# Grouped routing, gates in logarithms, one recurrence loop, delayed down products, and results added where they belong

**Profile.** How to read it: one execution, slowest core, us unless ns; L and a number is a source line. 1 busy time by engine, 2 the same in 40 slices (tenths; PEclk the granted TensorE clock), 3 DMA queues, 4 the chain that set the end, 5 groups by cost and what they waited for, 6 DMA issues and landing times.

```text
span 1454.8 us, 62393 instructions
## 1 busy us (share of the span) xinstructions
PE 1195.0 (82%) x26180; PEld 857.1 (59%) x26180; DVE 694.1 (48%) x1803; ACT 490.4 (34%) x1775; POOL 510.3 (35%) x390
## 2 busy tenths in 40 slices
PE   8999999899999987998674737742989888988970
PEld 4666666566666654444342313631779888988970
DVE  2333333223333324554999996521454455455437
ACT  2443444223333334443322222100344444435430
POOL 1111111300000001551777775675034454444440
PEclk9999999969999998999987877965999999889885
DMA  1111111213420042772000000322013223313109
GB/s 44 51 38 37 53 38 37 87 59 111 145 72 7 9 96 61 153 157 67 0 1 0 0 0 0 115 72 93 0 53 115 96 92 117 127 62 112 66 26 346
DMA packets 89028, 102.45 MB, mean 70 GB/s; under 512 B 9967, under 2 KB 70534, under 8 KB 88978
## 3 DMA queue, kind: packets, MB, share of 16 engines
q1 hardware_dynamic: 82066, 88.62, 20.7%
q0 software_dynamic: 6912, 13.14, 2.6%
HBM read 65.23 MB, written 42.28 MB: 74 GB/s over the span
## 4 chain that ended last, share of the span: by engine, by line
PE 61%; DVE 17%; issue 8%; DMA 4%; another core or an unknown queue 4%; ACT 3%; SPq 2%; POOL 1%; DVEq 0%; ACTq 0%; POOLq 0%
PE ps L541 12%; PE ps L782 10%; PE ps L521 8%; PE ps L524 8%; PE ps L504 8%; PE ps L793 5%; DVE eact_lo L1266 4%; DMA arena<-k_pad 3%; PE ps L689 2%; DVE arena L1145 2%; PE ps L703 2%; DVE arena L1137 2%; PE ps L592 1%; DVE arena L1143 1%
## 5 line engine op out<-in xcount | busy, mean ns | idle before, releaser
L1064 DVE STREAM_TRANSPOSE zt<-ps 128x32 f32<-128x32 f32 x1024 | 160.6, 195 | 375.5 <-PE ps L541 375.5
L823 ACT ACTIVATE hring<-zt 128x8 f32<-128x8 f32 x1024 | 158.5, 200 | 352.7 <-DVE zt L1064 352.5
L541 PE MATMUL ps<-wh,hring 128*8 128x64 f32 x8192 | 216.3, 223 | 8.6 <-issue 7.5
L521 PE MATMUL ps<-wx,xst 128*8 128x64 f32 x8192 | 213.3, 222 | 6.6 <-issue 6.4
L504 PE MATMUL ps<-zero 128*128 128x256 bf16 (+2 forms) x600 | 169.8, 285 | 3.6 <-DVE ps L1038 3.6
L541 PEld LDWEIGHTS ps<-wh,hring 128*8 128x8 f32 x8192 | 119.7, 88 | 73.9 <-issue 11.7
L364 POOL TENSOR_TENSOR big<-hring,zero 128x128 f32 (+1 forms) x64 | 29.0, 454 | 375.3 <-ACT hring L823 375.3
L524 PE MATMUL ps<-brow,tri 1*8 1x64 f32 x4096 | 151.8, 218 | 0.0
L521 PEld LDWEIGHTS ps<-wx,xst 128*8 128x8 f32 x8192 | 143.3, 91 | 9.3 <-issue 8.5
L473 POOL TENSOR_TENSOR ew_lo<-arena,ew_hi 128x2176 fp32r<-128x2176 f32 x16 | 77.9, 4871 | 151.3 <-issue 84.6
L782 PE MATMUL ps<-xgT_hi,ew_hi 128*128 128x320 f32 (+1 forms) x384 | 119.0, 310 | 2.4 <-issue 1.5
(11 more groups left out here) (156 smaller groups left out, 2132.8 us busy)
## 6 DMA issues: line engine op xcount, KB each, us to landing
arena<-k_pad SPq DMA_DIRECT2D x64, 256.0 KB, 6.7
slots_in<-mid SPq DMA_DIRECT2D x16, 642.5 KB, 6.5
mid<-slots_in SPq DMA_DIRECT2D x16, 642.5 KB, 4.3
results<-zero SPq DMA_DIRECT2D x16, 512.0 KB, 3.2
arena<-in_ex_down SPq DMA_DIRECT2D x16, 384.0 KB
arena<-in_ex_gate SPq DMA_DIRECT2D x16, 352.0 KB
arena<-in_ex_up SPq DMA_DIRECT2D x16, 352.0 KB
xst<-in_x_steps SPq DMA_DIRECT2D x64, 64.0 KB, 1.8
```

The lines of the kernel that those rows point to most:

```text
L521: nc.tensor.matmul(sums_at(bank, t)[Q * j:Q * j + B], xst[:, bank, k, t], wx[:, k, j * W:(j + 1) * W], start=t < 2 and k == 0, stop=False, ...
L541: last = nc.tensor.matmul(sums_at(bank, t)[Q * j:Q * j + B], hring[:, (n - 1) % (2 * G), k], wh[:, k, j * W:(j + 1) * W], start=False, sto ...
L823: nc.scalar.activation(hring[:, n, k], zt[:, n % 2, k * Q:k * Q + B], ACT.Tanh).then_inc(s_h, 1)
L1064: nc.vector.transpose(zt[:, n % 2, k * Q:(k + 1) * Q], sums_at(bank, t)[:, k * Q:(k + 1) * Q]).then_inc(s_zt, 1)
```

**Starting point.**

- time, median of 3: 1457.25 us
- profiled execution: 1456.74 us
- its span: 1454.8 us
- TensorE busy: 1195.0 us, 82%
- TensorE weight loads: 857.1 us
- VectorE busy: 694.1 us, 48%
- ScalarE busy: 490.4 us
- GpSimd busy: 510.3 us, 35%
- mean granted TensorE clock: 0.899

**Computes.**

```python
def rec(x, h0, Wx, Wh, b):                      # B=8, S=512, D=256
    h_t = tanh(x_t @ Wx + b + h_(t-1) @ Wh)     # 512 steps in series
def attn(u, A_log, D, C_re, log_dt):            # long convolution per channel
    K[m, t] = sum_n C_re[m, n] * exp(-exp(A_log[n]) * exp(log_dt[m]) * t)     # 64 states
    return causal_conv(u, K) + u * D
def gates(x, h0, W_f, b_f, W_i, b_i, W_h, b_h):
    f, i = sigmoid(x @ W_f.T + b_f), sigmoid(x @ W_i.T + b_i)
    s = f + i + 1e-8
    log_cum = cumsum(log(f / s + 1e-8), axis=1)
    scaling = exp(log_cum[last] - log_cum[previous step])
    return cumsum(scaling * (i / s) * (x @ W_h.T + b_h), axis=1) + exp(log_cum) * h0
def ffn(x):                                     # shared MLP and 16 experts, top 2, capacity 640
    probs = softmax(x @ router_w + router_b); vals, idx = top_k(probs, 2); vals /= sum(vals) + 1e-9
    pos = place of the pair (token, k) in the queue of its expert, dropped at 640 and over
    return x + mlp(x, shared weights) + sum_k vals_k * within_k * mlp(x, weights of expert idx_k)
    # mlp(h, wg, wu, wd) = (silu(h @ wg) * (h @ wu)) @ wd, F = 352
x = x + attn(rec(x, cond))
out = x + ffn(gates(x, cond))
```

**Modification.**

- The recurrence, on all engines, is one loop of 32 iterations, each with the kernel of 2 channel groups; it was 16 iterations with 4 groups and 16 without. The token loads and the blank slots go into its first 16 iterations.
- The convolution loses its zero products. Its decays are computed by ScalarE alone, with a scale of each partition, where GpSimd made the arguments.
- The gates work with logarithms on four half batches at a time: no reciprocal, and sums in place of running products. GpSimd has no part in them, and the loop over batches is written out.
- Routing runs in four groups of 8 token rows, three of them between the gates of later batches. A group's 16 scatters follow it. Each row carries its destination and its weight.
- The down products of an expert come after the next expert's gate and up products. VectorE computes the low parts of the weights, where GpSimd did.
- Results are scaled on the way out of PSUM and scattered into `out` by a DMA that adds, onto the sums stored there before. The `results` tensor, its zeroing, its reading back and the last sums are gone.

```diff
+            with sp.Fori(0, PIECES) as i:
+                ahead(i, 0)
+                sp.dma_start(xtok[:, bass.ds(i * (R // PIECES), R // PIECES)], x_tok[:, bass.ds(i * (R // PIECES), R // PIECES)]).then_inc(s_x, 16)
+                ahead(i, 1)
+                sp.dma_start(slots_in[bass.ds(i * CAP, CAP)].rearrange("(p t) d -> p (t d)", p=P), blank.rearrange("p t d -> p (t d)")).then_inc(s_zf, 16)
+                kernel_home(i)
+            ahead(PIECES, 0)
             for dst, src in late:
                 sp.dma_start(dst[:], src).then_inc(s_late, 16)
-
-            sp.wait_ge(s_kst, 16 + 16 * CG * NCH)
+            ahead(PIECES, 1)
+            kernel_home(PIECES)
+
...
-            with pool.Fori(0, NCH - 1) as i:
+            with pool.Fori(0, IT) as i:
                 keep(i, 0)
                 pool.wait_ge(s_zero, 1)
                 pool.wait_ge(s_kmm, i + 1)
-                decay_args(0, i + 1, s_kq)
+                kernel_args(i + 1)
                 keep(i, 1)
...
                 power_args(z, s + 2)
-                pool.wait_ge(s_zero, 1)
-                pool.wait_ge(s_qmm, 2 * s + 2)
-                decay_args(z, s + 2, s_qa)
...
-            def gate_products(n, b, z):
-                v = lambda m: gbuf[:, z, m]
-                started = not isinstance(n, int)
-                pool.wait_ge(s_zero, 1)
-                pool.wait_ge(s_r, n + 1)
-                pool.tensor_tensor(v(4), v(0), v(2), ALU.mult).then_inc(s_ap, 1)
-                if started:
-                    pool.wait_ge(s_zero, 1)
-                    pool.wait_ge(s_cs, n - 1)
-                pool.tensor_tensor(v(5), v(1), v(2), ALU.mult).then_inc(s_ip, 1)
-                pool.wait_ge(s_zero, 1)
-                pool.wait_ge(s_ip, n + 1)
-                pool.wait_ge(s_fic, 3 * n + 3)
-                pool.tensor_tensor(v(5), v(5), v(3), ALU.mult).then_inc(s_new, 1)
-                if started:
-                    hidden_sum(n - 2, b - 1, z)
-                if started or n == 1:
-                    scaled_new(n - 1, 1 - z)
...
             pool.wait_ge(s_zf, 16 * NE)
-            pool.wait_ge(s_idx, 1)
-            pool.wait_ge(s_late, LATE)
-            for k in range(K):
-                if k >= 1:
-                    pool.wait_ge(s_sc, 16 * R * k)
-                pool.tensor_copy(hid_tok[:, :, D], rows_to[:, k]).then_inc(s_rows, 1)
-                pool.wait_ge(s_rows, k + 1)
-                for r in range(R):
-                    pool.indirect_dma_start(out=slots_in[:, :], out_offset=bass.IndirectOffsetOnAxis(ap=idx[:, k, r:r + 1], axis=0),
-                                            in_=hid_tok[:, r, :], in_offset=None, bounds_check=NE * CAP - 1, oob_is_err=False).then_inc(s_sc, 16)
-
...
+            def rows_of(i, z):
                 pool.wait_ge(s_xg[z], 16 * i + 16)
-                if not first:
...
                 pool.tensor_copy(dest[:, z], xg[:, z, :, D]).then_inc(s_dest, 1)
-                if more:
-                    weights_lo(i + z, 1 - z, not (first and z == 0))
+
+            def results_home(i, z):
                 pool.wait_ge(s_dest, 2 * i + z + 1)
+                if i + z > 0:
+                    pool.wait_ge(s_yst[1 - z], 16 * CT * (i + z))
                 for t in range(CT):
                     pool.wait_ge(s_eev, 10 * i + 5 * z + t + 1)
                     pool.wait_ge(s_zero, 1)
-                    pool.indirect_dma_start(out=results[:, :], out_offset=bass.IndirectOffsetOnAxis(ap=dest[:, z, t:t + 1], axis=0),
-                                            in_=yo[:, z, t], in_offset=None, bounds_check=K * N - 1, oob_is_err=False).then_inc(s_yst[z], 16)
-            pool.wait_ge(s_yz, 16 * NCH)
-            weights_lo(0, 0, False)
+                    pool.indirect_dma_start(out=out[:, :], out_offset=bass.IndirectOffsetOnAxis(ap=dest[:, z, t:t + 1], axis=0),
+                                            in_=yo[:, z, t], in_offset=None, bounds_check=N + CAP - 1, oob_is_err=True, compute_op=ALU.add).then_inc(s_yst[z], 16)
...
-                    keep_up(FILL if more else 512)
-            IT = S // G // 2
-            with pe.Fori(0, NCH) as i:
+                    keep_up(FILL)
+            with pe.Fori(0, IT) as i:
                 for bank in range(2):
-                    steps(i, bank, True, True)
-            with pe.Fori(NCH, IT - 1) as i:
-                for bank in range(2):
-                    steps(i, bank, True, False)
-            for bank in range(2):
-                steps(IT - 1, bank, bank == 0, False)
...
                                                 start=g % 2 == 0, stop=False, skip_group_check=True, tile_position=(0, Q * j))
-                    if g < CG - 1:
-                        keep_up(128)
                 last.then_inc(s_tmm, 1)
-                keep_up(128)
 
...
+            def gate_up(i, z, first):
                 pe.wait_ge(s_xev, 6 * i + 3 * z + 3)
-                pe.wait_ge(s_wlo, 2 * i + z + 1)
+                pe.wait_ge(s_wlg, 2 * i + z + 1)
                 for m in range(6):
                     hf, f = m // 3, m % 3
...
+            def down(i, z, first, turn=None):
+                pe.wait_ge(s_wld, 2 * i + z + 1)
                 for t in range(CT):
                     pe.wait_ge(s_elo, 12 * i + 6 * z + (3 if (t + 1) * P <= HALF else 6))
                     if not (first and t < 2):
                         pe.wait_ge(s_eev, 10 * i + 5 * z + t - 1)
                     for f, (f0, fw) in enumerate(FT):
-                        for p, (a, w) in enumerate(((eact_hi, ew_hi[:, z]), (eact_hi, ew_lo[z]), (eact_lo, ew_hi[:, z]))):
+                        for p, (a, w) in enumerate(((eact_hi[z], ew_hi[:, z]), (eact_hi[z], ew_lo[z]), (eact_lo[z], ew_hi[:, z]))):
                             last = nc.tensor.matmul(ps[:, 4 + (z + t) % 2, 0:D], a[0:fw, f, t * P:(t + 1) * P], down_of(w)[0:fw, f], start=f == 0 and p == 0, stop=f == 2 and p == 2)
                     last.then_inc(s_edn, 1)
-                    if more and t == 2:
-                        inputs_turned(i + z, 1 - z, (2,))
+                    if turn is not None and t == 2:
+                        inputs_turned(*turn, (2,))
+
+            def expert(i, z, first, second, more):
+                gate_up(i, z, first)
+                if more:
+                    inputs_turned(*one_on(i, z), (0, 1))
+                if first:
+                    inputs_turned(*one_on(i, z), (2,))
+                else:
+                    down(*one_back(i, z), second, one_on(i, z) if more else None)
             inputs_turned(0, 0, (2,))
...
             def decays(s, z):
-                act.wait_ge(s_qa, s + 1)
-                nc.scalar.activation(qx[:, z], qx[:, z], ACT.Exp, scale=-1.0).then_inc(s_qe, 1)
+                act.wait_ge(s_dta, 1)
+                act.wait_ge(s_const, LOADED)
+                for g in range(CG):
+                    for h in range(NH):
+                        last = nc.scalar.activation(qx[:, z, NH * g + h], iota_t[:], ACT.Exp, scale=dta_q[:, bass.ds(CG * s + g, 1), h])
+                last.then_inc(s_qe, 1)
...
+            def gates(n):
+                t, z = n % NT, n % C
+                act.wait_ge(s_fmm, n + 1)
+                if n >= NT:
+                    act.wait_ge(s_hid, n - NT + 1)
+                for q in range(2):
+                    nc.scalar.activation(gbuf[:, t, q], ps[:, gate_bank(t, q), :], ACT.Sigmoid, bias=gb[:, q, z:z + 1]).then_inc(s_fi, 1)
+
+            def logarithms(n):
+                t = n % NT
+                act.wait_ge(s_sa, n + 1)
+                nc.scalar.activation(gbuf[:, t, 0], gbuf[:, t, 0], ACT.Ln, bias=consts[:, 6:7])
+                nc.scalar.activation(gbuf[:, t, 2], gbuf[:, t, 2], ACT.Ln, bias=consts[:, 5:6]).then_inc(s_ln, 1)
+
+            def exponentials(n):
+                t = n % NT
+                act.wait_ge(s_dif, n + 1)
+                for m in (3, 0):
+                    nc.scalar.activation(gbuf[:, t, m], gbuf[:, t, m], ACT.Exp).then_inc(s_ex, 1)
...
-            def sums(n, z):
-                dve.wait_ge(s_w, n + 1)
-                nc.vector.tensor_tensor_scan(gbuf[:, z, 7], gbuf[:, z, 5], zeros, 0.0, ALU.add, ALU.add).then_inc(s_cs, 1)
-
-            def divide(n, z):
-                v = lambda m: gbuf[:, z, m]
-                dve.wait_ge(s_fic, 3 * n + 2)
-                link(nc.vector.scalar_tensor_tensor(v(2), v(0), EPS, v(1), ALU.add, ALU.add))
-                nc.vector.reciprocal(v(2), v(2)).then_inc(s_r, 1)
-
-            def products(n, b, z):
-                v = lambda m: gbuf[:, z, m]
-                dve.wait_ge(s_ap, n + 1)
-                link(nc.vector.tensor_scalar(v(4), v(4), EPS, None, ALU.add))
...
+            def gate_sums(n):
+                t = n % NT
+                dve.wait_ge(s_fi, 2 * n + 2)
+                link(nc.vector.tensor_tensor(gbuf[:, t, 2], gbuf[:, t, 0], gbuf[:, t, 1], ALU.add))
```

(153 more changed lines are left out.)

754 lines of the change are left out of this document (345 added, 409 removed).

**Forecast.** Different engines were taken to bound different stages, such as the series of steps in the recurrence and VectorE in the gates. Sum: 1457 - 17 - 8 - 18 - 65 - 33 - 38 = 1278 us, between 1230 and 1335 in 8 cases of 10.

**Outcome.** Faster: a run takes 14.8% less time than it did.

The kernel after takes 1240.26 us (median of ten runs, 1236.57 to 1265.07) and the kernel before 1458.26 us on the same chips (1442.54 to 1471.85): a ratio of 0.8524, with a 95% interval of 0.8488 to 0.856. Three of the ten runs after fell in a slower state, and the ratio leaves them out.

The account below looks back on a forecast made before the run.

Parts of the forecast that it names:

- One recurrence loop, -17 us: Recurrence: one loop removes the hole of low clock and few matmuls where the second loop began, -17 us.
- Convolution, -8: Convolution: loses its zero products but stays near the pace of its Toeplitz reads, -8 us.
- Gates, -18, with 8.3 us a half batch: Gates, bound by VectorE: 8.3 us a half batch from 11.8; stage about 155 us from 173, -18.
- The long wait taken for instructions fetched while scatters hold the queues, -65: Routing and shared MLP: VectorE's 41.70 us wait taken for instruction fetching during scatters; -65 of some 200 us.
- No moved wait: Gates: part of the long wait was to move there, beside three of four scatter groups; no separate size given.
- Experts, 19.5 us each, -33: Experts: 19.5 us each from 21.6, down products delayed, transposes and a lower clock allowed for; -33 us.
- Last sums and reading back, -38: End of the kernel: the last sums, 11.57 us of them VectorE's, go with the reading back; -38 us.
- The feared case, scatters that wait from expert to expert, 1490 us: Experts: adding scatters wait for each other, 33 us an expert, about 1490 us whole; any slower outcome given 0.03.

**Why the prediction was right in its total and wrong in its steps.**

No one part carries the gain. Of 232 us between the traces, routing and shared MLP gave 79, the experts 61 and the gates 36. The two largest causes that the runs separate are close in size, and in both GpSimd's work held up another engine. The first is how the scatters were sent: late and in unbroken runs of 32, beside which TensorE starved. With that arrangement alone put back into the changed kernel, the stage of routing and shared MLP took 166.3 us where it took 113.8, that is 49 to 53 us (the lower figure against a run on the same chip), and the kernel 1291.5 us where it took 1240.3 on other chips. The second is the subtraction on GpSimd that gave the low parts of the expert weights. With it alone moved to VectorE, the experts of the kernel before took 299.5 us where they took 340.9, and the kernel 1411.4 us where it took 1465.6.

The prediction of 1278 us was 38 us over the outcome, inside its range. Its terms add up to 179 us where the traces differ by 232: the gates were named 18 us too low, routing and shared MLP 14, the experts 28, and the end 14 too high, which hid part of the rest. That the term for the long wait came as near as 65 to 79 is luck, since its mechanism was wrong.

- *One recurrence loop, -17 us.* Right: -19.7, and between 12 and 26 over all pairs of traces. Where the old loop was left, at 280 to 300 us, TensorE was busy 14.92 of 20 us at a clock of 0.67; the new trace shows 60.00 of 60 us busy at 1.00 there. The DMA view of the old hole has four packets of instructions, 0.07 MB together, beside token loads and blank slots; the new one has none of them. The Trainium skill, "Runtime: NRT & Kernel Launch", section "Instruction fetch mechanics", says that a sequencer fetches blocks of 16 KiB by a DMA queue of its own, at a cost mostly hidden, and that a branch to code not held stalls; the four packets agree with that size. That the hole is fetching was not isolated.
- *Convolution, -8.* The sign was right, -12.4 measured; that it stays near the pace of its Toeplitz reads fits the trace: TensorE, busy for 66.84 of 95 us without the zero products, spends 21.9 of its 28 idle us waiting for blocks read back. This stage was not tried by a run of its own.
- *Gates, -18, with 8.3 us a half batch.* The forecast of VectorE's new work was right in size: its nine instructions add up to 7.9 us, with three scans of 1.22 us. The stage was mis-measured at both ends: 173 us were counted for the kernel before, but between the last convolution sum and the last sum of the hidden state it is 201.1, and the same stretch after took 164.8 us where 155 were forecast. So the term was mis-sized and not the mechanism. Part of the gain is that GpSimd left the stage: two scans of each half batch took 2.17 and 2.22 us where GpSimd's instruction had begun before them, and 1.22 us without it. The Trainium skill, "SBUF — State Buffer", section "SBUF: two separate sides", says that VectorE with two inputs from SBUF and a GpSimd instruction that reads SBUF exclude each other for a whole instruction; the durations agree with that. A scan that began 0.2 us ahead of GpSimd's instruction took 1.25 us, and GpSimd's then took 2.10 in place of 1.27.
- *The long wait taken for instructions fetched while scatters hold the queues, -65.* The mechanism was wrong. In the 71 us of the stall, from 942 to 1013 us, two packets of instructions arrived, 0.03 MB. In the kernel before, with only a wait for landing after every 8 scatters, and the same code, the batches of the shared MLP ran 13.44 us apart, where they had taken up to 66. So the unbroken scatters were the cause. That run took 1437.0 us where the kernel before took 1465.6, since the scatters then ended last themselves: TensorE stood still until they were complete, and the stage fell by 30 us and not by more. Both halves of the change count, runs of 8 and a start beside the gates: in the changed kernel a late start in short runs made the stage 26 to 30 us longer, and unbroken runs another 23. Long runs in the early place were not tried. Routing by groups, which hides three quarters of the routing beside the gates, is the likely rest of the 79 us; this rest was not tried alone.
- *No moved wait.* The prediction let part of the stall come back beside the gates. It did not. The first two groups of scatters run beside the gates, and the third starts as they end. On one chip the gates took 167.3 us with the scatters in this place and 167.6 us with all of them held back.
- *Experts, 19.5 us each, -33.* The step that failed is the allowance for a lower clock and for transposes, 3.4 us on top of 16.1 us of products: an expert takes 17.4 us, with TensorE busy for all of it at a granted clock of 1.00, and the stage gained 61.2. Also, the larger part was not priced at all. With the low parts of the weights moved to VectorE alone, the kernel before took 1411.4 us where it took 1465.6, and its experts 299.5 us where they took 340.9. In every expert of before but the last, one subtraction of VectorE that the down products need began 1 us into GpSimd's of 4.88 us and took 4.27 us; without GpSimd beside it, it takes 0.48. With the down products put back to their old place in the changed kernel it took 1276.2 us, 36 more, and the experts' stage 327.1 us where it took 279.5 on the same chip: 2.0 us an expert at full clock and more where gaps had come and the clock was granted lower (20.9 us at 0.92). TensorE then waited 2.1 us in an expert for low parts of the down weights that VectorE had only just computed, so this bounds the worth of the delay from above; from 299.5 us with the low parts moved to the 279.7 of the changed kernel it is, with all else, 20 us. The clock is part of the gain too: one expert of before took 20.6 us at 1.00 and another 22.8 at 0.85.
- *Last sums and reading back, -38.* Too much by 14: the reading back is gone, but the scatters that add end last. The timeline of GpSimd at the end:

```profile
1203.19 1.55 POOL L446 DMA_INDIRECT out<-arena,dest  x1 [0.31 <-issue]
1207.82 1.54 POOL L446 DMA_INDIRECT out<-arena,dest  x1 [3.08 <-issue]
...
1213.37 1.55 POOL L446 DMA_INDIRECT out<-arena,dest  x1 [0.31 <-issue]
1215.22 1.54 POOL L446 DMA_INDIRECT out<-arena,dest  x1 [0.30 <-issue]
```

  The last expert's five follow an idle time of 3.08 us, 1.85 us apart. The trace names no releaser for it; the program waits there for the landing of the five before. Another 5.7 us pass from the end of the last to the end of the span. That makes the 18.7 us that are left.
- *The feared case, scatters that wait from expert to expert, 1490 us.* It does not come about: GpSimd is busy for 9 us of an expert's 17.4, its five scatters included, and TensorE is busy throughout.

**What to carry to other kernels.**

Look at what GpSimd does beside the engine that sets the pace: here one subtraction of 4.88 us held up an instruction of 0.48 us on the path, and beside unbroken runs of scatters two batches of the shared MLP took 87 us where they take 27. Read such instructions one by one in the timeline: a mean over the group, 1.43 us here, hid one of 4.27 us among three of 0.48. For indirect scatters beside TensorE's products, try an early place and short runs with a wait for landing between them, as both paid here; before counting on either alone, ask when the last scatter would land. When work moves from GpSimd to VectorE, ask what will wait for it there: here the delayed down products hid it. Where TensorE is the bound, a gap can cost more than its length, as the granted clock was lower in the stages with gaps (0.92 in the experts before, 0.99 after); so price an expert at the clock that the stage without gaps would have, and measure a stage's length between the same two events in both kernels.

**What the runs showed of the hardware.**

- Beside two unbroken runs of 32 indirect scatters, each of 128 rows, TensorE's products stood still for 4 to 8 us at a time and then came at one in about 2 us, and a batch of the shared MLP took as much as 66 us in place of 13.5. Runs of 8 with landing between them leave it at 13.4 us in one kernel and at 14 to 18 in another. How it comes about stays open; the DMA engines were busy for only 0.22 of the stall. The Trainium skill, "SBUF — State Buffer", section "SBUF: two separate sides", states that a DMA and a compute instruction cannot slow each other through SBUF; the slowing is measured, so the path must be another, or the rule has an exception here.
- In the rows read, an instruction of VectorE that began while an elementwise one of GpSimd was under way did not end before it did: a subtraction of 128x320 took 4.27 us in place of 0.48 beside GpSimd's of 4.88 us, and a scan of 128x512 took 2.17 in place of 1.22 us.
- A scatter that adds occupies GpSimd for 1.59 us in the mean, the plain one for 0.98 to 1.11, and the last one's landing took under 6 us.
